# Output weights and routers' operands loaded in other stages, and an add-and-turn in one stage, in a four-layer transformer kernel

## The chip, the core and the metric

The kernel runs on one core of one Trainium2 chip. The metric is the device time of one execution in microseconds (us), as the median of several runs. The program is one launch; activations stay in the core's on-chip memory (SBUF) from the first load to the last store, and weights are read from the chip's main memory where they are needed.

## The reference

The input `x` is 2 sequences of 512 tokens with 128 features. Four layers each add an attention part and a feed-forward part to it, and each part is fed by a "conditioning" block. Cut to its frame:

```python
x = x + L0_attn(L0_cond(x, ...))      # cond: 16-head attention with a position bias
x = x + L0_ffn(L0_cond2(x, ...))      # ffn: rerouted mixture of 8 experts
x = x + L1_attn(L1_cond(x, ...))      # cond: mixture of 8 experts + a shared one; attn: linear attention
x = x + L1_ffn(L1_cond2(x, ...))      # ffn: two matmuls with a sine phase term between
x = x + L2_attn(L2_cond(x, ...))      # attn: windowed attention
x = x + L2_ffn(L2_cond2(x, ...))      # ffn: 8 experts, each token takes one
x = x + L3_attn(L3_cond(x, ...))      # attn: a stack of 4 small transformer layers
x = x + L3_ffn(L3_cond2(x, ...))      # ffn: 8 experts, each token takes up to two
```

Three of these parts end with `x + h @ W + b`, where `h` is the attention's or the hidden layer's output. Each of the 4 small layers in `L3_attn` is

```python
x = x + self_attention(layer_norm(x, ln1_g[i], ln1_b[i]), Wq[i], Wk[i], Wv[i], Wo[i], bo[i])
h = layer_norm(x, ln2_g[i], ln2_b[i])
x = x + (gelu(h @ W1[i] + b1[i]) @ W2[i] + b2[i])
```

## The kernel before

A token's features lie either along a row (`X`, `Y`: 128 partitions x 8 tiles x 128) or down a column (`cols`, `Z`: 128 features x 1024 tokens). TensorE turns one form into the other with 8 transposes of 128x128.

The program is a list of **stages** run one after the other (`program`). A stage (`Stage`) owns its buffers and semaphores and holds one block, in which every engine has its own piece of code. A block ends when all engines, SyncE (SP) included, have come to its end. After it GpSimd (POOL) clears the stage's semaphores one by one, while the other engines go on. The order within an engine is the order of the code; nothing is scheduled. Names in a trace begin with the stage: `l1a_o_y` is the tile `y` of stage `l1a_o`. The end of a block is line L90. The stages that matter here:

- **Output products** (`columns_out`; stages `l1a_o`, `l1f_o`, `l2a_o`): SP starts the load of the weights and of the bias, TensorE and VectorE (DVE) wait for both, then TensorE multiplies (L1823) and DVE adds the bias (L1832) and the products (L1836) to `X`.
- **Add, then turn**, twice: `add_columns` (`l0s`, `l2s`) turns the feed-forward output to rows (L280) and adds it to `X` (L290). The next stage, `rows_to_columns` (`l0t`, `l2u`), turns `X` to columns (L250) and copies them out, half on DVE (L257), half on ScalarE (ACT, L262). In `l0s` SP also starts nine loads for the next experts (L1351 to L1359).
- **Routed experts** (`routed_mlps`; `l2f`, `l3f`): SP starts three small loads for the router (weights, bias, second biases; L1991 to L1993), then three per expert (L1995 to L1997). TensorE runs ten filler matmuls (`keep_busy`, L130), waits for the small loads, computes the logits (L2037) and begins the first expert (`up(0)`, L2014) when that expert's three loads have landed.
- **Layered attention** (`layered_attention`): a loop of 4 turns over a norm (`l3a_ln1`; both norms show as `l3a_ln`), the attention (`mixed_heads`, `l3a_mix`), a second norm and the hidden layer. The first norm also loads everything that the attention needs, the parts of `Wo` (`wog`, `wol`) and `bo` too, through `ahead`, and SP waits in the norm's block until all has landed (`wait_ahead`). In `mixed_heads` POOL normalises the scores in 16 steps (`normalise`, L2743), and adds `bo` to `Y` ahead of the first of them (L2746). TensorE turns the normalised scores (`turn`, L2588).

Of the kernel before, what the change touches and what calls it, by code (L numbers as in the profile page):

```python
# [12 lines left out]
F32 = mybir.dt.float32  # L13
# [3 lines left out]
ALU = mybir.AluOpType  # L17
# [3 lines left out]
P = 128  # L21
# [1620 lines left out]
def linear_attention(nc, name, I, pre, x_cols, X, C):  # L1642
# [3 lines left out]
    with ExitStack() as ctx:  # L1646
# [11 lines left out]
        outT = sb("outT", [P, TOK])  # L1658
        with Stage(nc, name + "_qkv") as st:
# [53 lines left out]
        with Stage(nc, name + "_feat") as st:  # L1713
# [6 lines left out]
            jobs += [(kT[:, t * P:(t + 1) * P], bd[:, :, :], kf[:, t, :]) for t in range(NT)]  # L1720

# [75 lines left out]
        columns_out(nc, name + "_o", outT, I[pre + "w_out"], X, I[pre + "b_out"])  # L1797


def columns_out(nc, name, x_cols, w, X, bias, K=1, held=None):  # L1800


    with Stage(nc, name) as st:
        ws, bs = held or (st.sb("w", [P, K, D]), st.sb("b", [P, D]))
        n_loads = 0 if held else 32
        y = st.ps("y", [P, NT, D])
        loaded, y_ready, chain = (st.sem(x) for x in ("loaded", "y_ready", "chain"))
        block = st.block()

        @block.sync  # L1810
        def _(sp):
# [16 lines left out]
        def _(dve):  # L1828
            link = Chain(dve, chain)
            if n_loads:  # L1830
                dve.wait_ge(loaded, n_loads)
# [7 lines left out]
def phase_ffn(nc, name, I, pre, x_cols, X, C, early):  # L1839
# [8 lines left out]
    with ExitStack() as ctx:  # L1848
        hidT = ctx.enter_context(nc.sbuf_tensor(f"{name}_hidT", [P, FCH, TOK], F32))
        with Stage(nc, name + "_h") as st:  # L1850
# [17 lines left out]
            @block.sync  # L1868
            def _(sp):
                sp.dma_start(w1[:, :], I[pre + "W1"]).then_inc(loaded, 16)  # L1870
                for n, v in enumerate(("b1", "quantum_phases", "quantum_weights_real", "quantum_weights_imag")):
                    sp.dma_start(vec[:, n, :], I[pre + v]).then_inc(loaded, 16)
                early(sp)

# [73 lines left out]
        columns_out(nc, name + "_o", hidT, I[pre + "W2"], X, I[pre + "b2"], K=FCH)  # L1948


def routed_mlps(nc, name, x_cols, I, router, w1, b1, w2, b2, func, top, capacity, c_scratch, dst, C, early=None):
# [7 lines left out]
    with Stage(nc, name) as st:  # L1959
# [16 lines left out]
        loaded, lt_out, b2_out, b2_in, lt_in, logits, chain, shifted, expd, mask_ready, counted = (  # L1976
            st.sem(x) for x in ("loaded", "lt_out", "b2_out", "b2_in", "lt_in", "logits", "chain", "shifted", "expd",
# [29 lines left out]
        def _(pe):  # L2007
# [26 lines left out]
            keep_busy(pe, ps[:, 0, :], C, 10)  # L2034
            pe.wait_ge(loaded, 48)
            for h in range(B):
                pe.matmul(ps[0:E, 3 + 4 * h, :], wr[:, :], x_cols[:, h * N:(h + 1) * N], start=True, stop=True)\  # L2037
                    .then_inc(lt_out, 1)
            pe.transpose(ps[:, 6, 0:E], b2s[:, :], C.ident[0:E, 0:E]).then_inc(b2_out, 1)
# [1069 lines left out]
```

## Time and profile before

| | |
|---|---|
| median of 3 runs | 2311.59 us (2309.07 to 2314.17) |
| the profiled execution | 2310.52 us |
| its span, first to last instruction | 2308.7 us |
| TensorE's mean granted clock in it | 0.919 of 2.4 GHz |
| busy in the span | TensorE 85%, DVE 52%, ACT 43%, POOL 30% |

The 1.8 us between span and time lie around the program. TensorE's clock has two levels, 2.4 GHz (granted clock 1.00) and 1.2 GHz (0.50). Fillers are matmuls whose result nobody reads.

### The profile page before, as it was taken

The page shows a single profiled execution, that of the slowest core. Times are in us where ns is not written, and L with a number is a line of the kernel's source. Part 1 is how long each engine was busy: PE and PEld are TensorE (multiplying, and loading weights), DVE is VectorE, ACT ScalarE, POOL GpSimd, SP SyncE. Part 2 cuts the span into 40 slices and gives each one's busy share as a digit, 9 for nine tenths or more (in the row PEclk, how much of TensorE's full clock was granted, in tenths as well). Part 3 has the DMA queues.
Part 4 walks back from the last instruction along what each step waited for, and adds up shares of the span by engine and source line. Part 5 has one row for each costly group of instructions (what it writes and reads, how often), then busy time and mean ns, then how long its engine had stood idle before and what let it go on. Part 6 is the DMA issues. An engine that isn't in the chain of part 4 may idle for free. (4 is left out here: it accounts for less than half of the span.)

```text
span 2308.7 us, 33650 instructions
## 1 busy us (share of the span) xinstructions
PE 1969.1 (85%) x10772; PEld 1076.5 (47%) x10772; DVE 1210.5 (52%) x3367; ACT 984.4 (43%) x2474; POOL 687.7 (30%) x761
## 2 busy tenths in 40 slices
PE   3799879987998866899488889979898797799898
PEld 2455535544564333456245634435455453455543
DVE  4677547746755554674754641154435343777311
ACT  1466236625644221664223524334434342566233
POOL 0177100007843200873030021134223140376011
PEclk8799979998999997899798989989979988899999
DMA  2730020003300001320100014000000004300220
GB/s 52 183 68 1 5 75 1 1 12 108 92 21 2 18 4 36 101 70 1 29 9 11 2 34 133 1 6 2 15 10 6 16 8 84 103 2 1 73 76 10
DMA packets 86027, 85.56 MB, mean 37 GB/s; under 512 B 23314, under 2 KB 62898, under 8 KB 85874
## 3 DMA queue, kind: packets, MB, share of 16 engines
q1 hardware_dynamic: 85874, 83.70, 12.9%
q8 instruction: 75, 1.23, 0.2%
q14 instruction: 78, 0.64, 0.1%
HBM read 82.96 MB, written 16.42 MB: 43 GB/s over the span
## 5 line engine op out<-in xcount | busy, mean ns | idle before, releaser
L117 ACT ACT_TABLE_LOAD x40 | 51.3, 1283 | 228.4 <-PEq L90 228.3
L801 ACT ACTIVATE l0b_at_S<-l0b_at_S,l0b_at_nmax 128x513 f32<-128x513 f32 (+3 forms) x128 | 71.2, 557 | 54.3 <-DVE l0b_at_nmax L845 38.5
L801 ACT ACTIVATE l1b_at_S<-l1b_at_S,l1b_at_nmax 128x513 f32<-128x513 f32 (+3 forms) x128 | 71.1, 556 | 54.1 <-DVE l1b_at_nmax L845 39.4
L801 ACT ACTIVATE l0c_at_S<-l0c_at_S,l0c_at_nmax 128x513 f32<-128x513 f32 (+3 forms) x128 | 71.1, 556 | 46.3 <-DVE l0c_at_nmax L845 30.4
L801 ACT ACTIVATE l3b_at_S<-l3b_at_S,l3b_at_nmax 128x513 f32<-128x513 f32 (+3 forms) x128 | 71.1, 556 | 45.7 <-DVE l3b_at_nmax L845 32.1
L801 ACT ACTIVATE l0a_at_S<-l0a_at_S,l0a_at_nmax 128x512 f32<-128x512 f32 (+3 forms) x128 | 71.0, 555 | 43.7 <-DVE l0a_at_nmax L845 43.6
L845 DVE CUSTOM_DVE_ANT_0 l0b_at_S<-l0b_at_psS,l0b_at_S,l0b_nnull 128x512 f32<-128x512 f32 (+3 forms) x128 | 65.0, 546 | 45.3 <-PE l0b_at_psS L735 33.5
L845 DVE CUSTOM_DVE_ANT_0 l1b_at_S<-l1b_at_psS,l1b_at_S,l1b_nnull 128x512 f32<-128x512 f32 (+3 forms) x128 | 65.0, 546 | 45.1 <-PE l1b_at_psS L735 33.6
L677 POOL TENSOR_TENSOR l0b_at_S<-l0b_at_bias,mask_bk 128x1024 f32<-128x1024 f32 (+1 forms) x64 | 87.8, 1406 | 0.0
L677 POOL TENSOR_TENSOR l1b_at_S<-l1b_at_bias,mask_bk 128x1024 f32<-128x1024 f32 (+1 forms) x64 | 87.8, 1405 | 0.0
L677 POOL TENSOR_TENSOR l3b_at_S<-l3b_T,mask_bf 128x1024 f32<-128x1024 f32 (+1 forms) x64 | 87.7, 1405 | 0.0
L677 POOL TENSOR_TENSOR l0c_at_S<-l0c_T,mask_bf 128x1024 f32<-128x1024 f32 (+1 forms) x64 | 87.7, 1403 | 0.0
L845 DVE CUSTOM_DVE_ANT_0 l0c_at_S<-l0c_at_psS,l0c_at_S,l0c_nnull 128x512 f32<-128x512 f32 (+3 forms) x128 | 65.1, 547 | 37.2 <-PE l0c_at_psS L735 32.7
L845 DVE CUSTOM_DVE_ANT_0 l3b_at_S<-l3b_at_psS,l3b_at_S,l3b_nnull 128x512 f32<-128x512 f32 (+3 forms) x128 | 65.0, 547 | 36.8 <-PE l3b_at_psS L735 32.3
L2743 POOL TENSOR_TENSOR l3a_mix_Pm<-l3a_mix_Pm,l3a_mix_rinv 128x512 f32<-128x512 f32 (+1 forms) x64 | 59.2, 931 | 68.2 <-DVE l3a_mix_rinv L2792 68.0
L845 DVE CUSTOM_DVE_ANT_0 l0a_at_S<-l0a_at_psS,l0a_T 128x512 f32<-128x512 f32 (+3 forms) x128 | 57.4, 487 | 41.2 <-PE l0a_at_psS L735 41.0
L2697 ACT ACTIVATE l3a_mix_Pm<-l3a_mix_ps,l3a_mix_nmax 128x256 f32<-128x256 f32 (+1 forms) x128 | 56.0, 445 | 41.9 <-DVE l3a_mix_nmax L2785 41.9
L2083 ACT ACTIVATE l2f_hid<-l2f_ps,l2f_b 128x512 f32<-128x512 f32 x64 | 44.0, 687 | 66.7 <-PE l2f_ps L2014 66.7
L2083 ACT ACTIVATE l3f_hid<-l3f_ps,l3f_b 128x512 f32<-128x512 f32 x64 | 43.7, 687 | 65.6 <-PE l3f_ps L2014 65.6
L2025 PE MATMUL l3f_ps<-l3f_hid,l3f_w 128*128 128x512 f32 x128 | 65.2, 593 | 2.7 <-DVE Z L2145 1.4
L2014 PE MATMUL l2f_ps<-Z,l2f_w 128*128 128x512 f32 x128 | 65.4, 594 | 1.4 <-DMA l2f_w<-in_L_ffn_W 1.4
L2014 PE MATMUL l3f_ps<-cols,l3f_w 128*128 128x512 f32 x128 | 65.5, 594 | 0.0
(1133 smaller groups left out, 4909.5 us busy)
## 6 DMA issues: line engine op xcount, KB each, us to landing
bias_copies_l0c<-bias_table_l0c SPq DMA_DIRECT2D x1, 5112.0 KB, 27.3
bias_copies_l0a<-bias_table_l0a SPq DMA_DIRECT2D x1, 5112.0 KB, 29.0
bias_copies_l3b<-bias_table_l3b SPq DMA_DIRECT2D x1, 5112.0 KB, 28.8
l0c_T<-bias_copies_l0c SPq DMA_DIRECT2D x4, 1024.0 KB, 9.1
l0a_T<-bias_copies_l0a SPq DMA_DIRECT2D x4, 1024.0 KB, 8.5
l0b_at_bias<-in_fside_16xSxS SPq DMA_DIRECT2D x16, 256.0 KB, 3.7
l1b_at_bias<-in_fside_16xSxS SPq DMA_DIRECT2D x16, 256.0 KB, 3.8
l2f_w<-in_L_ffn_W SPq DMA_DIRECT2D x16, 256.0 KB, 4.2
```

The costliest lines, as they stand in the source:

```text
L117: act.activation(st.sb(f"table_{func.name}{n}", [P, 1])[:, :], x, func, scale=0.0)
L677: pool.tensor_tensor(S[:, s % 2, qt, :, 1:1 + n], plain, mask[:, None, b * N:b * N + n].to_broadcast([P, 2, n]), ALU.add)\
L801: act.activation(x, x, ACT.Exp, bias=nmax[:, s % 2, qt, h:h + 1], scale=-1.0, accum_out=rsum[:, s % 2, qt, h:h + 1]).then_inc(probs, 1)
L845: dve.tensor_tensor_reduce(out=S[:, s % 2, qt, h, 1:1 + n], in0=psS[:, i % 2 * 2 + h, 0:n], in1=add, scale=-1.0, scalar=nnull[:, b * TPB + ...
L2014: pe.matmul(ps[:, j % 3, :], w1s[:, e, f * P:(f + 1) * P], x_cols[:, h * N:(h + 1) * N], start=True, stop=True).then_inc(h_out, 1)
L2025: last = pe.matmul(ps[:, 4 + e % 2 * B + h, :], w2s[:, e, f, :], hid[:, j % 4, :], start=f == 0, stop=f == FCH - 1, skip_group_check=True)
L2083: act.activation(hid[:, j % 4, :], ps[:, j % 3, :], func, bias=b1s[:, e, f:f + 1]).then_inc(h_in, 1)
L2697: act.activation(Pm[:, i % 4, h, lo:2 * P], ps[:, pair * 2 + h, lo:2 * P], ACT.Exp, bias=nmax[:, i % 4, h:h + 1], accum_out=rsum[:, i % 4, ...
L2743: pool.tensor_tensor(x, x, rinv[:, i % 4, :].unsqueeze(2).to_broadcast([P, 2, 2 * P - lo]), ALU.mult)\
```

## The change

It has four parts.

- `columns_out` no longer loads anything. `output_loads` names the two loads, and SP starts them in an earlier stage of the same part: `l1a_feat`, `l1f_h`, `l2a_at`.
- The routers' three small operands live in buffers of the whole program (`RouterLoads`). They are loaded in `l2t`, two stages ahead of `l2f`, and in `l3t`, just ahead of `l3f`. The ten fillers are gone.
- The loads of `Wo` and `bo` move from the first norm to `mixed_heads`. POOL adds `bo` after its 14th normalising step, TensorE waits for the weights before its first output product.
- `add_and_turn` replaces the two pairs of stages `l0s`/`l0t` and `l2s`/`l2u`. For the second pair `cols` and `Z` change roles in what follows.

```diff
+def add_and_turn(nc, name, cols, rows, out_cols, ident, early=None):
+    with Stage(nc, name) as st:
...
+            for t in range(NT):
+                last = pe.transpose(turned[:, t, :], cols[:, t * P:(t + 1) * P], ident[:, :])
+                if t % TPB == TPB - 1:
+                    last.then_inc(turned_ready, 1)
+            for t in range(NT):
+                if t % TPB == 0:
+                    pe.wait_ge(summed, t // TPB + 1)
+                last = pe.transpose(back[:, t, :], rows[:, t, :], ident[:, :])
+                if t % TPB == TPB - 1:
+                    last.then_inc(back_ready, 1)
...
+                dve.tensor_tensor(part, part, turned[:, h * TPB:(h + 1) * TPB, :], ALU.add).then_inc(summed, 1)
+            dve.wait_ge(back_ready, 2)
+            dve.tensor_copy(out_cols[:, N:2 * N], back[:, TPB:NT, :])
...
+            act.wait_ge(back_ready, 1)
+            act.activation(out_cols[:, 0:N], back[:, 0:TPB, :], ACT.Copy)
...
+            ahead = output_loads(wo, bo, I[pre + "w_out"], I[pre + "b_out"])
+
+            @block.sync
+            def _(sp):
+                st.load_ahead(sp, ahead)
+                st.wait_ahead(sp, ahead)
...
-            if not held:
-                sp.dma_start(ws[:, :, :], w.rearrange("(c p) n -> p c n", p=P)).then_inc(loaded, 16)
-                sp.dma_start(bs[:, :], row_to_all(bias, D)).then_inc(loaded, 16)
...
-            if n_loads:
-                pe.wait_ge(loaded, n_loads)
...
+    def start(self, sp, router, bias, b2):
+        sp.dma_start(self.router[:, :], router).then_inc(self.small_in, 16)
+        sp.dma_start(self.bias[:, :], column(bias, E)).then_inc(self.small_in, 16)
+        sp.dma_start(self.b2s[:, :], b2).then_inc(self.small_in, 16)
+        self.n += 48
...
-            keep_busy(pe, ps[:, 0, :], C, 10)
-            pe.wait_ge(loaded, 48)
+            R.wait(pe)
...
                     pe.wait_ge(go_in, B)
+                    st.wait_ahead(pe, late)
...
             for i in range(STEPS):
                 normalise(i)
+                if i == 13:
+                    st.wait_ahead(pool, late)
+                    pool.tensor_tensor(Y[:, :, :], Y[:, :, :], bo[:, None, :].to_broadcast([P, NT, D]), ALU.add)\
+                        .then_inc(bias_in, 1)
```

How the instructions move, as the two programs' lists show. SP's queue in one turn of the layered attention's loop, from the last two loads of `wg` on (`L76` is a load of `load_ahead`, a second `L90` ends the attention's block):

```order
 L76 DMA l3a_wg<-in_L_attn_Wq 128x64
 L76 DMA l3a_wg<-in_L_attn_Wk 128x64
+L90 UNCONDITIONAL_BRANCH
+L2625 UNCONDITIONAL_BRANCH
+L76 ISA
+L76 DMA l3a_bo<-in_L_attn_bo 128x128
 L76 ISA
 L76 DMA l3a_wog<-in_L_attn_Wo 64x128
+L76 REGISTER_ALU
 L76 DMA l3a_wol<-in_L_attn_Wo 16x128
 L76 ISA
```

The norm's block now ends after seven of the former thirteen loads, and the rest follow in the next block, `bo` first.

POOL's queue in `l3a_mix` before, from the second run of prefix sums on:

```order
L2764 TENSOR_TENSOR l3a_mix_cum<-l3a_mix_cum 64x2x65 x3
L2743 TENSOR_TENSOR l3a_mix_Pm<-l3a_mix_Pm,l3a_mix_rinv 128x512 x2
L2770 TENSOR_TENSOR l3a_ctxs<-l3a_mix_cum,l3a_own 64x448 x2
L2775 TENSOR_TENSOR l3a_ctxs<-l3a_ctxs,l3a_mix_rk 64x2x448
L2743 TENSOR_TENSOR l3a_mix_Pm<-l3a_mix_Pm,l3a_mix_rinv 128x512 x3
```

and the same place after the change:

```order
L2836 TENSOR_TENSOR l3a_mix_cum<-l3a_mix_cum 64x2x65 x3
L2813 TENSOR_TENSOR l3a_mix_Pm<-l3a_mix_Pm,l3a_mix_rinv 128x512 x2
L2842 TENSOR_TENSOR l3a_ctxs<-l3a_mix_cum,l3a_own 64x448 x2
L2847 TENSOR_TENSOR l3a_ctxs<-l3a_ctxs,l3a_mix_rk 64x2x448
L2813 TENSOR_TENSOR l3a_mix_Pm<-l3a_mix_Pm,l3a_mix_rinv 128x512
L2820 TENSOR_TENSOR Y<-Y,l3a_bo 128x1024
L2813 TENSOR_TENSOR l3a_mix_Pm<-l3a_mix_Pm,l3a_mix_rinv 128x512 x2
```

The addition of `bo` now stands between the last three normalising steps, and no longer ahead of all sixteen.

TensorE's queue after the last expert product of `l0f`, before:

```order
L90 UNCONDITIONAL_BRANCH
L277 UNCONDITIONAL_BRANCH
L280 MATMUL l0s_turned<-ident,Z 128x128 x8
L90 UNCONDITIONAL_BRANCH
L247 UNCONDITIONAL_BRANCH
L250 MATMUL l0t_turned<-ident,X 128x128 x8
L90 UNCONDITIONAL_BRANCH
L1421 UNCONDITIONAL_BRANCH
L1459 MATMUL l1c_ps<-experts_gcol,experts_group 8x2
```

and after the change:

```order
L90 UNCONDITIONAL_BRANCH
L283 UNCONDITIONAL_BRANCH
L286 MATMUL l0s_turned<-ident,Z 128x128 x8
L292 MATMUL l0s_back<-ident,X 128x128 x8
L90 UNCONDITIONAL_BRANCH
L1462 UNCONDITIONAL_BRANCH
L1500 MATMUL l1c_ps<-experts_gcol,experts_group 8x2
```

The two sets of transposes stand in one block, with no end of a block between them.

## Rows read from the trace of the kernel before

**Rows 1.** The page, part 1: busy time, share of the span, instructions

```profile
PE 1969.1 (85%) x10772; PEld 1076.5 (47%) x10772; DVE 1210.5 (52%) x3367; ACT 984.4 (43%) x2474; POOL 687.7 (30%) x761
```

**Rows 2.** Timeline around `l1a_o`: start, duration, engine, instruction, idle before and its releaser

```profile
872.73 1.22 DVE L1832 TENSOR_TENSOR X<-X,l1a_o_b 128x1024 f32<-128x1024 f32 x1 [3.87 <-DMA l1a_o_b<-in_L_attn_b_out]
...
877.56 1.64 DVE L170 BATCH_NORM_STATS2 l1b_ln_stats<-X 128x6 f32<-128x128 f32 x8 [0.30 <-PEq L90]
```

**Rows 3.** Timeline around `l1f_o`

```profile
1147.45 2.25 ACT L1939 ACTIVATE l1f_hidT<-l1f_h_h 128x1024 f32<-128x1024 f32 x2 [0.21 <-DVE l1f_h_h L1913]
...
1153.47 9.38 PE L1823 MATMUL l1f_o_y<-l1f_o_w,l1f_hidT 128*128 128x128 f32 x64 [24.16 <-DMA l1f_o_b<-in_L_ffn_b]
```

**Rows 4.** Timeline around `l2a_o`

```profile
1326.13 0.20 ACT L2401 ACTIVATE l2a_OT<-l2a_at_psO 128x32 f32<-128x32 f32 x1 [0.55 <-PE l2a_at_psO L2362]
...
1330.50 3.79 PE L1823 MATMUL l2a_o_y<-l2a_o_w,l2a_OT 128*128 128x128 f32 x16 [4.41 <-DMA l2a_o_b<-in_L_attn_bo]
```

**Rows 5.** Timeline from `l0s` to `l1c`; SPq is SP issuing a load

```profile
767.54 0.44 SPq L1359 DMA_DIRECT2D experts_down<-in_L_cond_w_down  x1
...
768.73 1.94 PE L250 MATMUL l0t_turned<-ident,X 128*128 128x128 f32 x8 [4.14 <-PEq L90]
...
771.60 0.19 PE L1459 MATMUL l1c_ps<-experts_gcol,experts_group 64*8 64x2 f32 x2 [0.93 <-PEq L90]
```

**Rows 6.** Timeline from `l2s` to `l3c`

```profile
1497.20 1.28 DVE L290 TENSOR_TENSOR X<-X,l2s_turned 128x512 f32<-128x512 f32 x2 [0.96 <-PE l2s_turned L280]
...
1502.28 0.19 PE L1459 MATMUL l3c_ps<-experts_gcol,experts_group 64*8 64x2 f32 x2 [0.93 <-PEq L90]
```

**Rows 7.** Timeline: end of `l3a_ln1`, first work of `l3a_mix` in turn one

```profile
1548.70 0.33 SPq L76 DMA_DIRECT2D l3a_wg<-in_L_attn_Wk  x1
...
1551.77 0.78 ACT L226 ACTIVATE l3a_xc<-l3a_ln_turned,l3a_ln_s,l3a_ln_g 128x512 f32<-128x512 f32 x1 [4.04 <-PE l3a_ln_turned L236]
...
1555.35 1.28 ACT L117 ACT_TABLE_LOAD   x1 [2.81 <-PEq L90]
```

**Rows 8.** Timeline: the same table load in turns two, three and four

```profile
1648.73 1.28 ACT L117 ACT_TABLE_LOAD   x1 [2.82 <-PEq L90]
...
1747.76 1.28 ACT L117 ACT_TABLE_LOAD   x1 [2.46 <-PEq L90]
...
1840.65 1.28 ACT L117 ACT_TABLE_LOAD   x1 [2.19 <-PEq L90]
```

**Rows 9.** Loads by size and median us from issue to landing

```profile
l3a_wg<-in_L_attn_Wk SPq DMA_DIRECT2D x4, 32.0 KB, 1.7
```

**Rows 10.** Timeline: first products of `l3a_mix` in turns one and two

```profile
1555.39 3.67 PE L2654 MATMUL l3a_mix_ps<-l3a_xc,l3a_wl 128*128 128x512 f32 x8 [3.72 <-PEq L90]
...
1648.77 5.37 PE L2654 MATMUL l3a_mix_ps<-l3a_xc,l3a_wl 128*128 128x512 f32 x8 [3.74 <-PEq L90]
```

**Rows 11.** Timeline: POOL and TensorE in `l3a_mix`, turn one

```profile
1555.88 2.36 POOL L2746 TENSOR_TENSOR Y<-Y,l3a_bo 128x1024 f32<-128x1024 f32 x1 [12.11 <-SPq L90]
...
1596.59 3.03 POOL L2743 TENSOR_TENSOR l3a_mix_Pm<-l3a_mix_Pm,l3a_mix_rinv 128x512 f32<-128x512 f32 x3
...
1601.04 0.60 PE L2588 MATMUL l3a_mix_ps<-ident,l3a_mix_Pm 128*128 128x128 f32 x4
```

**Rows 12.** Timeline: start of `l2f`

```profile
1376.64 2.32 PE L130 MATMUL l2f_ps<-filler,identb 128*128 128x512 bf16 x10 [0.93 <-PEq L90]
...
1377.69 0.35 SPq L1995 DMA_DIRECT2D l2f_w<-in_L_ffn_W  x1
...
1382.34 1.12 PE L2014 MATMUL l2f_ps<-Z,l2f_w 128*128 128x512 f32 x2 [1.41 <-DMA l2f_w<-in_L_ffn_W]
```

**Rows 13.** Timeline: start of `l3f`

```profile
2176.45 4.42 PE L130 MATMUL l3f_ps<-filler,identb 128*128 128x512 bf16 x10 [0.93 <-PEq L90]
```

**Rows 14.** Windows, turns two and three: length; busy PE, PEld, DVE, ACT, POOL; clock; DMA

```profile
1638.20:1737.60 99.40, 86.24 (x514) 50.26 (x514) 40.40 (x128) 38.00 (x102) 29.13 (x29) 0.85 0.04 9
1737.60:1830.50 92.90, 79.72 (x514) 45.70 (x514) 40.14 (x128) 38.01 (x102) 29.11 (x29) 0.93 0.05 10
```

More of the change, by code:

```diff
@@ L275, in _, with add_columns @@
                 early(sp)
+        @block.tensor
+        def _(pe):
+            for t in range(NT):
[8 more added lines that the diff above has]
+                    last.then_inc(back_ready, 1)
+        @block.vector
+        def _(dve):
+            for h in range(B):
+                dve.wait_ge(turned_ready, h + 1)
+                part = rows[:, h * TPB:(h + 1) * TPB, :]
+                dve.tensor_tensor(part, part, turned[:, h * TPB:(h + 1) * TPB, :], ALU.add).then_inc(summed, 1)
+            dve.wait_ge(back_ready, 2)
+            dve.tensor_copy(out_cols[:, N:2 * N], back[:, TPB:NT, :])
+        @block.scalar
+        def _(act):
+            act.wait_ge(back_ready, 1)
+            act.activation(out_cols[:, 0:N], back[:, 0:TPB, :], ACT.Copy)
+def add_columns(nc, name, cols, rows, ident, add=True):
+    with Stage(nc, name) as st:
+        turned = st.ps("turned", [P, NT, P])
+        turned_ready = st.sem("turned_ready")
+        block = st.block()
         @block.tensor
@@ L1946, in _, with __init__, sb, wait @@
                 relu(FCH - 1)
-        columns_out(nc, name + "_o", hidT, I[pre + "W2"], X, I[pre + "b2"], K=FCH)
-def routed_mlps(nc, name, x_cols, I, router, w1, b1, w2, b2, func, top, capacity, c_scratch, dst, C, early=None):
+        columns_out(nc, name + "_o", hidT, w2, X, b2, K=FCH)
+class RouterLoads:
+    def __init__(self, nc, ctx, life):
+        def sb(n, shape):
+            return ctx.enter_context(nc.sbuf_tensor("routed_" + n, shape, F32))
+        self.router, self.bias, self.b2s = sb("router", [P, E]), sb("bias", [E, 1]), sb("b2s", [E, D])
+        self.small_in, self.n = life.sem("routed_small_in"), 0
+    def start(self, sp, router, bias, b2):
[3 more added lines that the diff above has]
+        self.n += 48
+    def wait(self, eng):
+        eng.wait_ge(self.small_in, self.n)
+def routed_mlps(nc, name, x_cols, R, w1, b1, w2, func, top, capacity, c_scratch, dst, C, early=None):
     FCH = w1.shape[2] // P
@@ L2295, in windowed_attention, with _ @@
             block = st.block()
+            ahead = output_loads(wo, bo, I[pre + "Wo"], I[pre + "bo"])
+            @block.sync
+            def _(sp):
+                st.load_ahead(sp, ahead)
+                st.wait_ahead(sp, ahead)
             @block.gpsimd
@@ L2559, in mixed_heads, with _ @@
         block = st.block()
+        @block.sync
+        def _(sp):
+            st.load_ahead(sp, late)
+            st.wait_ahead(sp, late)
         def first(t):
```

93 lines of the change are left out of this document (45 added, 48 removed).

## The prediction

> **What bounds the kernel now.** I read the page first. TensorE is busy for 85% of the span [rows 1], but no engine is the bound throughout: the program is a row of stages, and between two of them nothing is hidden. So I read the timeline at each boundary that the change touches, for three things: when the last result of a stage is there, when the next stage's first work starts, and what released it. Where nothing but the end of a block lies between, the gap is 0.30 us: DVE in `l1b_ln` starts 0.30 us after its last work in `l1a_o` [rows 2]. Everything above 0.30 us at such a place is waiting on the path, because no engine has other work.
>
> The profiled execution took 2310.5 us (a span of 2308.7 and 1.8 around it), 1.1 below the median of the runs. All sums go against 2310.5.
>
> **Output products, three places.** The loads start only when the stage starts, and TensorE and DVE wait for both. In `l1a_o` DVE, which made the last piece of `outT` itself, stands idle for 3.87 us [rows 2]. In `l1f_o` the last `hidT` is ready at 1147.45 + 2.25 = 1149.70 and the products start at 1153.47, 3.77 later [rows 3]. In `l2a_o` it is 1326.13 + 0.20 = 1326.33 against 1330.50, 4.17 later [rows 4]. With the operands there, 0.30 is left of each: 3.57 + 3.47 + 3.87 = 10.9 us saved. The bias addition (1.22 us, rows 2) runs beside the first products as before: sixteen of them take 3.79 us [rows 4], half of them 1.9. In the earlier stages the loads are SP's only work, or stand ahead of nine loads for a later stage. They must land before the host stage ends. I take them as free there, since those stages compute for tens of us and a load here is on the path for at most 4.2 [rows 4].
>
> A sentence from outside the sum: the Trainium skill (DMA: Bandwidth & Descriptors, the section on the anatomy of one DMA on the GpSimd path) fits a load's time as about 2.0 us fixed plus bytes by 436 GB/s, mostly the wait for the write's receipt. An estimate by it, for a 64 KB load, is 2.2 us per place and 6.5 in all. The gaps of rows 2 to 4 are nearly twice that, and the trace decides.
>
> **Add and turn, two places.** In `l0s` the block cannot end before SP has issued its ninth load at 767.54 + 0.44 = 767.98. TensorE's next work, the turn of `l0t`, starts at 768.73, and `l1c` starts at 771.60 [rows 5]. In the new stage the second turn is done while SP still issues, so `l1c` starts where `l0t` did: 771.60 - 768.73 = 2.9 us saved.
> In `l2s` there is no SP work. DVE's two additions take 1.28 us, the first ending at 1497.84 [rows 6]. The second turn follows it. Eight transposes take 1.94 us at the lower clock [rows 5], and half that at the upper. The last copy is about 0.7 (half a row tile, like an addition), then 0.30. That gives 1497.84 + 1.94 + 0.7 + 0.3 = 1500.8 with the lower clock and 1499.8 with the upper, but not before the second addition ends at 1498.48 and half a turn, a copy and a block's end follow, 1500.0. Against 1502.28 the gain is 1.5 to 2.3; I take 1.8, near the middle, since TensorE's clock there is not certain.
>
> **Loads of `Wo` and `bo`, four turns.** ACT's last work in the norm ends at 1552.55, and its first in the attention starts at 1555.35 [rows 7]. The idle times of the four turns are 2.81, 2.82, 2.46 and 2.19, in sum 10.28 [rows 7, 8]. All of it is SP waiting for loads. In the changed kernel the last load in this block is the second `wg`, issued at 1548.70 and landed 1.7 later [rows 7, 9], so at 1550.4, 2.1 us before ACT is done. The norm's own arithmetic becomes the bound, and of each gap 0.30 is left: 10.28 - 1.20 = 9.1 us saved.
> The six loads now go out at the start of `l3a_mix`. They are wanted 40 us later, so the waits on them cost nothing. The moved addition of `bo` is another thing. It takes 2.36 us [rows 11]. Ahead of the first normalising step it cost nothing, since POOL was idle for 12.11 us [rows 11]. Now it stands after step 13. The last three steps ran from 1596.59 to 1599.62, 1.01 each. With the addition, step 14 ends at 1596.59 + 1.01 + 2.36 + 1.01 = 1600.97, and TensorE turned its scores at 1601.04 [rows 11]. That fits by less than 0.1 us. What waits behind it: step 15, TensorE's last two turns, the values, the output product of the second half. I take 0, and bound it by 0 and by the whole addition, 4 x 2.36 = 9.4.
>
> **Routers, two places.** With three loads fewer ahead of it, the first expert load is issued at the stage's start and not 1.05 us later, at 1377.69 [rows 12]. The first expert product of `l2f` was released by a load [rows 12], so it moves by those 1.05 us, not by the whole wait for the router. For `l3f` I take the same. Together 2.1 us.
> Against it stands the clock. In `l3f` the ten fillers took 4.42 us, in `l2f` 2.32 [rows 12, 13]: `l3f` started at the lower clock, and the fillers used that time up while the loads came. Without them the router's own matmuls run there, then TensorE idles until the first expert's weights land, and so the rise comes later, perhaps in the middle of the expert products. What this costs no row shows for this place. The nearest are rows 14: turn two spent 0.15 x 2 = 30% of 99.4 us at the lower clock, turn three 14% of 92.9, so 17 us more of it made 6.5 us, 0.38 for each. Bounds: nothing, and 7 us more of the lower clock at both places, 5.3. I take 3 in sum, more for `l3f`.
>
> This is where the Trainium skill speaks against the change: TensorE: Matmul & The Clock Gate, in the section on what is actually happening in its clock gate, says that the throttled state is the default and activity releases it. By that rule taking ten matmuls out of an idle stretch is a loss by itself. The gap in the rows between 4.42 and 2.32 agrees with it. What it would be worth is the rival on the routers below.
>
> **The clock after the norm.** Turns two to four started their first products at the lower clock, 5.37 us against 3.67 in turn one [rows 10], after TensorE had idled 3.7. With 2.5 us less idle, most of these falls should go. Two of three give 2 x 1.7 = 3.4 us; bounds 0 and 5.1.
>
> **Sum.** 10.9 + 2.9 + 1.8 + 9.1 + 2.1 - 3 + 3.4 = 27.2 us. 2310.5 - 27.2 = 2283.3, and 2284 for the median, which lies 1.1 above the profiled execution.
>
> **The rivals.**
> *The gain of the clock stays away, the routers pay.* The first products stay slow (3.4 less) and the routers cost their bound (2.3 more): 2284 + 5.7 = 2290. For it: where TensorE idles is what changes, and rows 14 show that equal work differs by 6.5 us through the clock. Against: there is less idle time at nine places and more at two.
> *The addition of `bo` is on the path.* The margin of less than 0.1 us [rows 11] is used up, and each turn of the loop pays up to 2.36: 2284 + 9.4 = 2293. For it: POOL works without a pause there. Against: in turns where TensorE is at the lower clock it comes later and the margin grows.
> *The loads were not what held the stages.* If something else, such as POOL's semaphore clearing, kept the next stage back, `columns_out` and the norms would give half: 2284 + 10 = 2294. Against: the releaser in rows 2 to 4 is the bias load itself.
> *Slower than before.* The late addition leaves TensorE idle in each turn, its clock falls there, and the rest of the attention and the second norm run at the lower level as in turn two. Price per turn 2.36 + 6.5 [rows 11, 14], in four turns 35.4: 2284 + 35.4 = 2319. It turns the result from where a turn loses more than 27 / 4 = 6.8 us, which the addition alone can't do; it needs the fall of the clock in all four. Turn two had that fall without the addition, so it is partly in the time before already.
>
> **How the numbers follow.** The likeliest case, all waits gone and a clock as I take it, has 0.75 and a range of its own from 2277 to 2290. The clock rival has 0.10, the addition on the path 0.07, the loads that held nothing 0.04, slower 0.02, and 0.02 is left for a change that comes out within 0.2%, about 4.6 us, which is what a measurement of this kernel can tell from no change. The range goes from 2276, where nothing is paid for the fillers and all three falls after the norm go, with some luck of the clock elsewhere, to 2294, which takes in the first three rivals. Faster 0.95, same 0.03, slower 0.02.
>
> **What would show it.** In the changed profile: 0.3 us between the last result and the first product in `l1a_o`, `l1f_o`, `l2a_o`; `l1c` 5.0 to 5.5 us after the first transpose of `l0s`; no L250 work in the two merged places; about 0.3 us of idle ACT ahead of the table load in each turn; first products of 3.7 us in most turns; POOL's L2820 done before TensorE's second-to-last turn begins. I am wrong if the gaps are still 2 us or more, if TensorE waits for POOL near the end of `l3a_mix`, or if the first experts of `l3f` run at 0.50 for long.

## The result and the profile after

The changed kernel took 2274.7 us (median of 4 executions, 2267.3 to 2276.8) against 2310.3 of the kernel before, run beside it: ratio 0.984, interval 0.983 to 0.985. The forecast was 2284 with a range from 2276 to 2294. The direction and the places of the gain were right; the gain was 35.6 us where 27 had been worked out, and the median lies 1.3 us below the range.

The profiled execution is the one of 2267.3, 7 us below the median; that matters below. Its page, part 1, against [rows 1]:

```profile
PE 1930.5 (85%) x10693; PEld 1060.3 (47%) x10752; DVE 1208.5 (53%) x3367; ACT 984.6 (43%) x2474; POOL 688.1 (30%) x761
```

TensorE is busy for 38.6 us less. Three things make that up: 20 fillers are gone, its clock was 0.934 in place of 0.919, and part of it is only the record. Of the 79 matmuls fewer (10693 against 10772) the change takes out 20, the weight loads being 20 fewer too; the other 59 are fillers whose weight loads this trace has and whose matmuls it lacks. So the busy times of TensorE in the traces of before and after are not compared below; lengths and clocks are.

The timeline at the output products (start, duration, engine, instruction, idle before and its releaser), to be laid beside [rows 2 to 4]:

```profile
862.25 0.69 DVE L1842 TENSOR_TENSOR l1a_outT<-l1a_kv_psN,l1a_kv_den 128x512 f32<-128x512 f32 x1
863.49 2.90 PE L1864 MATMUL l1a_o_y<-l1a_wo,l1a_outT 128*128 128x128 f32 x12 [5.48 <-PEq L90]
...
1138.30 2.25 ACT L1983 ACTIVATE l1f_hidT<-l1f_h_h 128x1024 f32<-128x1024 f32 x2 [0.21 <-DVE l1f_h_h L1957]
1140.85 9.16 PE L1864 MATMUL l1f_o_y<-l1f_w,l1f_hidT 128*128 128x128 f32 x64 [19.45 <-PEq L90]
...
1312.26 0.20 ACT L2464 ACTIVATE l2a_OT<-l2a_at_psO 128x32 f32<-128x32 f32 x1 [0.55 <-PE l2a_at_psO L2425]
1312.76 3.75 PE L1864 MATMUL l2a_o_y<-l2a_wo,l2a_OT 128*128 128x128 f32 x16 [0.54 <-PEq L90]
```

From the last input to the first product there are 0.55, 0.30 and 0.30 us, and the releaser is the end of the block (L90), no longer a load.

The stage `l0s` begins like this in the kernel before:

```profile
763.53 1.06 PE L280 MATMUL l0s_turned<-ident,Z 128*128 128x128 f32 x8 [0.93 <-PEq L90]
```

The merged stage `l0s`, against that row and [rows 5], and then `l2s`, against [rows 6]:

```profile
760.59 1.07 PE L286 MATMUL l0s_turned<-ident,Z 128*128 128x128 f32 x8 [0.93 <-PEq L90]
...
762.00 1.25 PE L292 MATMUL l0s_back<-ident,X 128*128 128x128 f32 x8 [0.34 <-DVE X L301]
...
764.61 0.44 SPq L1400 DMA_DIRECT2D experts_down<-in_L_cond_w_down  x1
...
765.79 0.19 PE L1500 MATMUL l1c_ps<-experts_gcol,experts_group 64*8 64x2 f32 x2 [2.53 <-PEq L90]
...
1480.81 1.28 DVE L301 TENSOR_TENSOR X<-X,l2s_turned 128x512 f32<-128x512 f32 x2 [0.97 <-PE l2s_turned L286]
...
1483.84 0.19 PE L1500 MATMUL l3c_ps<-experts_gcol,experts_group 64*8 64x2 f32 x2 [1.03 <-PEq L90]
```

In `l0s` the second turn is done at 763.3, SP issues its ninth load until 765.05, and `l1c` starts 5.20 us after the first transposes; before it was 771.60 - 763.53 = 8.07. In `l2s` the next stage starts 3.03 us after the additions do.

The end of the norm and the first products in turns one, two and three, against [rows 7, 8, 10]:

```profile
1531.75 0.78 ACT L226 ACTIVATE l3a_xc<-l3a_ln_turned,l3a_ln_s,l3a_ln_g 128x512 f32<-128x512 f32 x1 [4.13 <-PE l3a_ln_turned L236]
1532.78 1.28 ACT L117 ACT_TABLE_LOAD   x1 [0.26 <-PEq L90]
...
1621.59 1.28 ACT L117 ACT_TABLE_LOAD   x1 [0.26 <-PEq L90]
1621.63 1.95 PE L2724 MATMUL l3a_mix_ps<-l3a_xc,l3a_wl 128*128 128x512 f32 x4 [1.18 <-PEq L90]
...
1709.29 6.32 PE L2724 MATMUL l3a_mix_ps<-l3a_xc,l3a_wl 128*128 128x512 f32 x8 [1.17 <-PEq L90]
```

ACT is idle for 0.26 us in all four turns, 1.04 in sum where it was 10.28. TensorE is idle for 1.18 us and no longer 3.1 to 3.7. The eight first products take 3.67 us in turns one, two and four, and 6.32 in turn three, where the clock is at its lower level for most of them. Before, they took 3.67, 5.37, 5.37 and 5.17. So two of the three slow starts are gone.

POOL's late addition of `bo`, against [rows 11]:

```profile
1573.55 2.34 POOL L2820 TENSOR_TENSOR Y<-Y,l3a_bo 128x1024 f32<-128x1024 f32 x1
...
1575.85 2.03 POOL L2813 TENSOR_TENSOR l3a_mix_Pm<-l3a_mix_Pm,l3a_mix_rinv 128x512 f32<-128x512 f32 x2
1577.00 0.60 PE L2657 MATMUL l3a_mix_ps<-ident,l3a_mix_Pm 128*128 128x128 f32 x4
...
1578.33 0.60 PE L2657 MATMUL l3a_mix_ps<-ident,l3a_mix_Pm 128*128 128x128 f32 x4
```

POOL's last step ends at 1577.88 and TensorE's last turn starts at 1578.33 without a wait in front of it: in this turn the addition fits.

Then the four turns of `l3a_mix`, each from its first product to the norm that follows (length; busy PE, PEld, DVE, ACT, POOL; granted clock; DMA). The kernel before:

```profile
1555.40:1613.40 58.00, 52.34 (x430) 34.37 (x431) 25.87 (x63) 25.51 (x84) 26.77 (x28) 0.93 0.00 1
1648.70:1712.80 64.10, 58.46 (x430) 38.17 (x430) 26.07 (x63) 25.63 (x83) 26.78 (x28) 0.82 0.00 0
1747.80:1805.70 57.90, 52.27 (x430) 33.78 (x430) 25.89 (x63) 25.59 (x83) 26.76 (x28) 0.94 0.00 0
1840.70:1900.10 59.40, 53.78 (x430) 35.38 (x430) 25.96 (x63) 25.59 (x83) 26.76 (x28) 0.90 0.00 0
```

and the changed kernel:

```profile
1532.80:1588.80 56.00, 49.30 (x424) 33.26 (x431) 25.90 (x63) 25.52 (x84) 26.73 (x28) 0.97 0.01 4
1621.60:1676.40 54.80, 48.10 (x424) 32.48 (x431) 25.90 (x63) 25.53 (x84) 26.73 (x28) 1.00 0.01 2
1709.30:1768.20 58.90, 52.23 (x424) 34.23 (x430) 25.98 (x63) 25.59 (x84) 26.72 (x28) 0.93 0.01 2
1802.60:1857.40 54.80, 48.10 (x424) 32.47 (x430) 25.88 (x63) 25.52 (x83) 26.73 (x28) 1.00 0.01 2
```

DVE, ACT and POOL are busy for the same time in all eight turns. The length follows the granted clock (the third number from the end) to within about 1 us: 54.8 us at 1.00, 57.9 to 58.9 at 0.93 and 0.94, 64.1 at 0.82. Before, the four took 239.4, in this execution 224.5: 14.9 of its 43.2 us of difference in span lie here, where the forecast had 3.4. What the rest of the program lost, 2308.7 - 239.4 = 2069.3 against 2265.5 - 224.5 = 2041.0, is 28.3 us, where the forecast had 27.2 - 3.4 = 23.8.

### The profile page after: what moved, and what is told of

It reads as the page before. It is cut to its first block and busy times, and to the rows that moved or that the text cites. A ratio compares the mean times of both kernels' runs of the same rounds, so it can differ in the third digit from the quotient of the medians.

```text
span 2265.5 us, 33549 instructions
## 1 busy us (share of the span) xinstructions
PE 1930.5 (85%) x10693; PEld 1060.3 (47%) x10752; DVE 1208.5 (53%) x3367; ACT 984.6 (43%) x2474; POOL 688.1 (30%) x761
## 5 line engine op out<-in xcount | busy, mean ns | idle before, releaser
L2813 POOL TENSOR_TENSOR l3a_mix_Pm<-l3a_mix_Pm,l3a_mix_rinv 128x512 f32<-128x512 f32 (+1 forms) x64 | 59.3, 931 | 151.8 <-DVE l3a_mix_rinv L2864 151.5
L886 DVE CUSTOM_DVE_ANT_0 l1b_at_S<-l1b_at_psS,l1b_at_S,l1b_nnull 128x512 f32<-128x512 f32 (+3 forms) x128 | 65.1, 547 | 44.6 <-PE l1b_at_psS L776 32.7
```

What stands on the lines that cost most here:

```text
L886: dve.tensor_tensor_reduce(out=S[:, s % 2, qt, h, 1:1 + n], in0=psS[:, i % 2 * 2 + h, 0:n], in1=add, scale=-1.0, scalar=nnull[:, b * TPB + ...
L2813: pool.tensor_tensor(x, x, rinv[:, i % 4, :].unsqueeze(2).to_broadcast([P, 2, 2 * P - lo]), ALU.mult)\
```

## The experiments

**Theory.** The waits were sized rightly; what was sized wrongly is TensorE's clock in `l3a_mix`, which a shorter idle time in the norm favours. **Rivals.** The extra comes from another part of the change (the output products and merged stages, the routers, POOL's place for `bo`), or the first executions were a lucky draw. All kernels ran beside the kernel before.

**Each part alone.** First the late loads of the layered attention:

```diff
-                              (wg[:, 1, :], matrix("Wk")[:, LW:D]), (wog[:, :], matrix("Wo")[LW:D, :]),
...
+            mixed_heads(nc, name + "_mix", xc, Y, wl, wv, wg, wol, wog, bo, vl, vg, ctxs, own, C,
+                        ((bo[:, :], row_to_all(row("bo"), D)), (wog[:, :], matrix("Wo")[LW:D, :]),
```

> The kernel before with one part of the change: the loads of Wo and bo go out in l3a_mix, and POOL adds bo after its 14th normalising step. Theory (the clock in l3a_mix is what the sum had too small): the norm's four gaps give 9.3 us, and the shorter idle time keeps TensorE at the upper level in l3a_mix, so the whole gain is 16 to 21 us and little of l3a_mix is at 0.50. Rival (this part is worth what the forecast has, and the rest came from other parts): 9 to 13 us, with l3a_mix as slow as before.

Measured: 2297.0 (2285.3 to 2304.4, nine executions) against 2310.2, ratio 0.994 (0.992 to 0.996): 13.2 us, of which the norm's gaps explain 9.2. It lies at the top of the rival's 9 to 13 and below the theory's 16 to 21, and its trace sides with the rival: the four turns of `l3a_mix` still took 236.0 us, 3.4 less than before. In turns one, two and three the clock fell in the same place. Turn one in three windows:

```profile
1550.50:1575.40 24.90, 23.01 (x176) 14.64 (x176) 13.97 (x32) 14.07 (x46) 10.79 (x10) 1.00 0.03 7
1575.40:1585.60 10.20, 10.14 (x59) 6.25 (x57) 3.23 (x8) 2.90 (x12) 2.55 (x5) 0.50 0.01 2
1585.60:1609.70 24.10, 20.43 (x199) 13.96 (x197) 8.81 (x24) 8.69 (x27) 13.46 (x13) 1.00 0.00 1
```

The fall at the start of the turn is gone in all four turns (first products of 3.67 us each), as forecast. In its place the clock falls 25 us in, for 10.2 us, with TensorE busy 23.01 of the 24.9 us ahead. The forecast had looked at the first products alone. Outside `l3a_mix` this kernel took 2295.3 - 236.0 = 2059.3, which is 10.0 less than before. That is near the 9.2 of the loads partly by luck: 2.2 of it lie ahead of `l0s`, where this kernel is the same as the one before (761.31 against 763.53), and 7.7 in the loop itself.

**The same with `bo` early.** The load of `bo` goes first in the norm, and POOL adds it ahead of its first step, as before. Against the kernel of the late loads:

```diff
+                       ahead=((bo[:, :], row_to_all(row("bo"), D)), (wl[:, 0, :, 0:HD], local("Wq")),
...
+            pool.tensor_tensor(Y[:, :, :], Y[:, :, :], bo[:, None, :].to_broadcast([P, NT, D]), ALU.add)\
+                .then_inc(bias_in, 1)
             for i in range(STEPS):
                 normalise(i)
-                if i == 13:
-                    st.wait_ahead(pool, late)
-                    pool.tensor_tensor(Y[:, :, :], Y[:, :, :], bo[:, None, :].to_broadcast([P, NT, D]), ALU.add)\
-                        .then_inc(bias_in, 1)
```

> The same, but bo is loaded first of all in the norm and POOL adds it ahead of its first normalising step, as before. Theory: the clock does not depend on where POOL adds, so the time is that of the run with the late addition within 3 us. Rival (the attention got faster because POOL's 2.4 us no longer stand ahead of the first scores): this one keeps only the 9 to 10 us of the norm's gaps and is 5 us or more slower than the other.

Measured: 2298.5 (2295.8 to 2304.8), ratio 0.995 (0.994 to 0.996), so 1.4 us from the one before, with intervals that overlap. Where POOL adds is worth nothing that can be measured. The rival on POOL's place falls, for the gain as for the loss. The trace says the same more sharply: where the clock falls 25 us in for 10.2 us, a turn takes 59.3, 59.3 and 59.4 us here, and 59.2 and 59.3 with the late addition. Its four turns sum to 241.0 us, more than before's 239.4. So neither trace of the shorter norm alone shows the gain in `l3a_mix` that the theory wanted.

**Output products and merged stages.** Both parts of the change, nothing else:

```diff
+            ahead = output_loads(wo, bo, I[pre + "w_out"], I[pre + "b_out"])
...
+        add_and_turn(nc, "l0s", Z, X, cols, C.ident, early=lambda sp: W.grouped(sp, "l1c", I, "L1_cond_"))
```

> The kernel before with the output products' loads in earlier stages and the two merged add-and-turn stages, nothing else. Theory: these parts give what the gaps showed, 10.9 + 4.7 = 15.6 us, and 14 to 18 with what the clock does. Rival (the extra gain is here): 20 us or more.

Measured: 2292.7 (2290.7 to 2293.2), ratio 0.993 (0.991 to 0.994), 17.5 us. In the traces, outside `l3a_mix`, it is 2069.3 - (2291.4 - 237.7) = 15.6 us, the very sum of the five terms. One pair of executions can't be that exact, since the program ahead of `l0s` alone differs by more between traces (below), but the gain of the medians, 17.5 us (14 to 20 by the interval), leaves the rival's 20 or more hardly any room. The extra gain is not here.

**Routers.** The loads ahead, the fillers out:

```diff
-            keep_busy(pe, ps[:, 0, :], C, 10)
-            pe.wait_ge(loaded, 48)
+            R.wait(pe)
```

> The kernel before with the routers' operands loaded ahead and without the ten fillers, nothing else. By the sum: 2.1 us of issue time saved against 3 us of clock, so 1 us slower, bounds 2 us faster and 3 us slower. The profile of the changed kernel showed l3f no shorter and l2f about 1 us shorter, so I expect 0 to 2 us faster. Rival (the fillers' removal is the extra gain): 5 us or more faster.

Measured: 2309.6 (2307.9 to 2316.0), ratio 1.000 (0.999 to 1.001), 0.6 us less by the medians. The forecast had 0.9 us slower; nothing that can be measured is what came, and the rival of 5 us falls. The three partial gains, 13.2 + 17.5 + 0.6 = 31.3 us, are within the width of their intervals of the whole, 35.6.

**The changed kernel again.**

> The changed kernel itself once more, for more executions and a second trace. Theory (the gain beyond the waits is the clock in l3a_mix, which differs between executions): the median stays within 3 us of 2274.7, and in this trace the four turns of l3a_mix differ among themselves by 2 to 5 us according to where the granted clock is 0.50. Rival (the extra is structural): all four turns are near 55 us again.

Measured: 2283.5 (2275.6 to 2287.1), ratio 0.988 (0.986 to 0.990), almost the forecast, and 9 us from the first median for the same kernel. The expectation of 2274.7 +- 3 fell. The one on the trace held in kind: the turns differ, and by 8.2 us where 2 to 5 were expected. Its four turns of `l3a_mix`:

```profile
1535.90:1590.70 54.80, 48.09 (x424) 32.48 (x431) 25.87 (x63) 25.50 (x84) 26.71 (x28) 1.00 0.01 4
1623.70:1683.50 59.80, 53.15 (x424) 34.93 (x430) 25.95 (x63) 25.61 (x83) 26.69 (x28) 0.90 0.01 2
1716.30:1779.30 63.00, 56.48 (x424) 37.09 (x432) 26.48 (x64) 25.68 (x84) 26.77 (x28) 0.83 0.01 2
1812.00:1871.30 59.30, 52.45 (x424) 34.86 (x430) 25.96 (x63) 25.63 (x84) 26.76 (x28) 0.91 0.01 2
```

In sum 236.9, against 224.5 in the first trace, while the rest, 2277.8 - 236.9 = 2040.9, is within 0.1 us of the first trace's 2041.0. Where do two turns of one execution part? Turns one and three, cut at the same places, 12 and 25 us in:

```profile
1535.90:1547.90 12.00, 10.66 (x65) 7.20 (x67) 3.84 (x8) 5.08 (x13) 0.61 (x1) 1.00 0.05 13
1547.90:1560.90 13.00, 11.87 (x110) 7.45 (x109) 10.11 (x25) 9.07 (x33) 10.16 (x9) 1.00 0.00 1
1560.90:1578.90 18.00, 15.34 (x162) 10.42 (x166) 9.45 (x26) 10.14 (x36) 13.86 (x16) 1.00 0.01 2
...
1716.30:1728.30 12.00, 10.66 (x65) 7.20 (x67) 3.83 (x8) 5.08 (x13) 0.61 (x1) 1.00 0.04 11
1728.30:1741.30 13.00, 11.87 (x110) 7.45 (x109) 10.11 (x25) 9.07 (x33) 10.16 (x9) 1.00 0.00 0
1741.30:1759.30 18.00, 17.30 (x107) 10.58 (x109) 6.11 (x16) 6.72 (x25) 6.94 (x12) 0.53 0.00 0
```

TensorE did the same to the hundredth of a us for 25 us, at the full clock both times. Then it kept it in turn one and was at 0.53 for 18 us in turn three. What stands in these 25 us does not decide alone whether the clock falls.

**Fillers in the norm, waits left in.** The kernel before, with one line behind the turn in `l3a_ln1`:

```diff
+            if after:
+                keep_busy(pe, spare[:, :], keep, after)
```

with `after` at 12.

> The kernel before with twelve more fillers behind the turn in l3a_ln1, so that TensorE works through most of its 3.7 us of waiting; the waits themselves stay. Theory (the idle time brings the clock down at the start of l3a_mix): no first products at 0.50 in turns two to four, and 3 to 6 us less in all, less if the clock falls later in l3a_mix instead, as it did 25 us in with the late loads alone. Rival (the clock is not moved by this idle time): within 1 us of the kernel before.

Measured: 2303.2 (2294.3 to 2314.8, twelve executions) against 2310.6, ratio 0.997 (0.995 to 0.999). The four turns, with the waits of the loads left in:

```profile
1558.10:1616.00 57.90, 51.23 (x424) 34.70 (x430) 25.98 (x63) 25.50 (x83) 26.79 (x28) 0.92 0.01 1
1651.00:1705.80 54.80, 48.09 (x424) 32.46 (x430) 25.88 (x63) 25.52 (x83) 26.76 (x28) 1.00 0.00 0
1742.00:1798.20 56.20, 49.58 (x424) 33.23 (x430) 25.88 (x63) 25.48 (x83) 26.76 (x28) 0.97 0.00 0
1834.30:1892.40 58.10, 51.32 (x424) 34.42 (x432) 25.88 (x64) 25.57 (x84) 26.78 (x28) 0.93 0.00 0
```

227.0 in sum and not 239.4, and no first product at the lower clock (3.67 us in each turn). This is the direct test of the mechanism: with nothing changed but TensorE's idle time in the norm, the median falls by 7.4 us (2.5 to 11 by the interval), more than the 3 to 6 expected of this run and the 3.4 of the forecast. How much of that lies in the attention is less sure, for there is one trace: its turns are 12.4 us shorter, and the rest of it, 2301.0 - 227.0 = 2074.0, is 4.7 longer than before, 2.2 of them ahead of `l0s`. Turn two, with POOL's addition at the old place, takes 54.8 us at 1.00, as in the changed kernel with the late one: the addition costs nothing.

**Fillers at the routers.** Ten of them back in the changed kernel, at the old place:

```diff
+            keep_busy(pe, ps[:, 0, :], C, 10)
             R.wait(pe)
```

> The changed kernel with the ten fillers back ahead of the routers' products, in l2f and l3f. By the sum: the router's products then come 2.3 us later in l2f and 4.4 later in l3f, but both wait less for the first expert's weights; the clock price of 3 us is won back: 0 to 3 us faster. Rival (the fillers were worth nothing): within 1 us, or slower by what they take.

and ten behind the router's products:

```diff
             pe.transpose(ps[:, 6, 0:E], R.b2s[:, :], C.ident[0:E, 0:E]).then_inc(b2_out, 1)
+            keep_busy(pe, ps[:, 0, :], C, 10)
             up(0)
```

> The changed kernel with ten fillers between the routers' products and the first expert product, where TensorE waits for weights (about 2 us idle in each place, while ten fillers take 2.3 us at the upper clock and up to 4.5 at the lower). Theory: up to 2 us faster, from l3f, where the first six expert products ran at 0.50. Rival: fillers at the lower clock are longer than the wait, so the first expert starts later and the time is the same or up to 2 us more.

Measured: 2277.7 (2267.3 to 2288.1), ratio 0.986 (0.984 to 0.989), and 2278.6 (2273.5 to 2284.1), ratio 0.986 (0.984 to 0.988), beside 0.988 (0.986 to 0.990) of the changed kernel. The three can't be told apart, so neither theory is borne out by a gain, and no cost of the fillers can be measured either.

**Fillers in the attention.** 22 of them where TensorE waits for another engine, three of the five groups behind an added wait (`o_in`), for example

```diff
             def global_heads(b):
                 if b:
+                    pe.wait_ge(o_in, 6)
+                    fill(6)
                     pe.wait_ge(go_in, b)
```

first in the changed kernel, then in the kernel before, with the changed kernel beside them.

> The changed kernel with 22 more fillers in l3a_mix, each group where TensorE waits for another engine (four ahead of the second scores, three ahead of the second contexts, four and six around the linear heads, five behind the last product). Theory (what sets the length of l3a_mix is where TensorE's clock falls, and it falls after stretches in which TensorE has pauses): turns of 54.8 to 57 us, hardly any of them at 0.50, and 8 to 15 us less than the changed kernel beside it. Rival (the falls come from elsewhere, or the fillers stand in the way): the same time or a few us more, with turns of 59 to 63 us.

> The kernel before with the same 22 fillers. Theory: what the clock costs in l3a_mix is a state of both kernels and not of the change; the four turns, 239.5 us together in the trace of before, come to 225 to 230, so 8 to 15 us less than before. Rival (with the long norm the clock falls at the start of l3a_mix whatever stands in it): 3 us or less.

> The changed kernel beside these two, for the comparison and a third trace. Outside l3a_mix the two traces so far are 28.3 us shorter than before, both. Theory: so is this one, within 2 us, and what it has more or less is the length of the four turns of l3a_mix.

Measured: 2272.9 (2270.8 to 2274.6), ratio 0.984 (0.983 to 0.985); before with fillers 2308.1 (2301.2 to 2311.3), ratio 0.999 (0.998 to 1.000); the changed kernel 2278.0 (2270.7 to 2285.8), ratio 0.986 (0.983 to 0.988). The theory's 8 to 15 us fell for both: 5.1 and 1.5. The kernel before with fillers did what its rival said, 3 us or less: the first products of its turns took 6.03, 6.11, 6.26 and 5.87 us, so with the long norm the clock falls at the start of all four, turn one included. Its turns sum to 232.7 us and the rest to 2308.1 - 232.7 = 2075.4, 6.7 less and 6.1 more than before. The first kernel's turns:

```profile
1533.90:1589.00 55.10, 52.18 (x446) 34.41 (x453) 26.00 (x63) 25.55 (x84) 26.74 (x28) 1.00 0.01 4
1623.20:1681.10 57.90, 55.02 (x446) 35.40 (x452) 25.99 (x63) 25.63 (x83) 26.73 (x28) 0.95 0.01 2
1714.20:1772.50 58.30, 55.45 (x446) 35.51 (x452) 26.00 (x63) 25.59 (x83) 26.72 (x28) 0.94 0.01 2
1806.90:1862.00 55.10, 52.17 (x446) 34.40 (x452) 26.00 (x63) 25.52 (x83) 26.73 (x28) 1.00 0.01 2
```

TensorE is 4 us busier, a turn at 1.00 is only 0.3 longer, and none is over 58.3. Two of the four are at 55.1; the other two, at 57.9 and 58.3, are over the 57 that the theory allowed, with the fall at their start (first products of 5.37 and 6.14 us). Executions lie within 4 us of each other where the changed kernel's beside it spread over 15. The trace of the changed kernel had 236.8 us in `l3a_mix` and 2276.2 - 236.8 = 2039.4 outside, as expected.

**Fillers in norm and attention.** Nine more in `l3a_ln1`:

```diff
+                keep_busy(pe, spare[:, :], keep, KEEP_NORM + more[0])
...
+                    if h:
+                        keep_busy(pe, spare[:, :], keep, more[1])
```

> The changed kernel with the 22 fillers in l3a_mix and nine more in l3a_ln1: three ahead of its turn, one between the halves, five behind it. Theory (idle time in the norm brings the clock down at the start of l3a_mix, as in turns two and three of the run with fillers in l3a_mix alone): no fall from 2 us ahead of l3a_mix to 5 us into it, turns near 55 us, and 2 to 6 us less than with the fillers in l3a_mix alone (2272.9). Rival: in turn one the norm runs at the lower clock and nine fillers more hold back its transposes, so 0 to 2 us more.

> The changed kernel beside it. If the first median, 2274.7 of four executions, was a draw from executions that lie between 2267 and 2287, this one's median is between 2274 and 2283 and single executions lie 10 us or more apart. If the kernel has a steady time that the chip sets, five executions agree within 4 us.

Measured: 2274.9 (2272.9 to 2275.7), ratio 0.984 (0.983 to 0.986), and the changed kernel beside it 2268.7 (2267.3 to 2276.1), ratio 0.983 (0.981 to 0.985). The turns with fillers:

```profile
1539.40:1594.50 55.10, 52.18 (x446) 34.40 (x453) 25.98 (x63) 25.51 (x84) 26.71 (x28) 1.00 0.02 4
1630.20:1687.30 57.10, 54.16 (x446) 35.39 (x453) 26.00 (x63) 25.53 (x84) 26.72 (x28) 0.96 0.01 2
1720.30:1775.30 55.00, 52.16 (x446) 34.36 (x452) 25.99 (x63) 25.44 (x83) 26.72 (x28) 1.00 0.01 2
1811.00:1867.90 56.90, 54.04 (x446) 35.24 (x452) 25.99 (x63) 25.50 (x83) 26.70 (x28) 0.96 0.01 2
```

No fall at the start of a turn, 224.1 us in sum, as the theory wanted. But the time did not follow. From one turn's end to the next one's start there are 1630.2 - 1594.5 = 35.7, 33.0 and 35.7 us, 104.4 together; the changed kernel beside it (turns 1533.8 to 1588.6, 1621.8 to 1681.7, 1714.4 to 1770.4, from 1803.1) needs 33.2, 32.7 and 32.7, 98.6. The 2.6 us that the fillers win in the attention are more than given back in the norms and the hidden layer, 5.8 us; another 4.3 lie ahead of `l0s` (765.86 against 761.52), where the two kernels are the same. The expected 2 to 6 us did not come: 2.0 more than with the fillers in the attention alone, which is the rival's number, though at the same ratio. Neither of the two kernels with fillers is told apart from the changed one, which beside them was 5.1 us slower and 6.2 us faster. The changed kernel's own expectations both failed: its median lies below 2274 to 2283, and its five executions spread over 8.8 us, more than 4 and less than 10.

**All executions of the changed kernel.** The four medians are 2274.7, 2283.5, 2278.0 and 2268.7. The 19 executions go from 2267.3 to 2287.1 with a median of 2275.6; ten are below 2276 and nine in the predicted range. The kernel before lay between 2303.7 and 2315.3 in all its executions. The four traces, `l3a_mix` and the rest (span less `l3a_mix`):

| trace | us | `l3a_mix` | the rest |
|---|---|---|---|
| before | 2310.5 | 239.4 | 2069.3 |
| changed, first | 2267.3 | 224.5 | 2041.0 |
| changed, second | 2279.6 | 236.9 | 2040.9 |
| changed, third | 2278.0 | 236.8 | 2039.4 |
| changed, fourth | 2267.3 | 226.7 | 2038.8 |

## Why the prediction was right in kind and too small

*Output products, 10.9.* Right. The gaps are 0.55, 0.30 and 0.30 us against the 0.30 that was taken each time, so 10.7 are saved. The kernel of these parts alone lost 15.6 us outside `l3a_mix`, with the merged stages' 4.7 in it, so no cost of the loads to the earlier stages shows. The estimate beside the sum took 64 KB for all three places; `l1f_o_w` is 256 KB in the trace. Nothing rests on it.

*Merged stages, 2.9 and 1.8.* Right: 8.07 - 5.20 = 2.87 in `l0s`. In `l2s` the additions start at 1480.81 and `l3c` at 1483.84, 3.03 us apart where [rows 6] have 5.08, so 2.05. The third trace has the same; in the second and fourth the second set of transposes ran at the lower clock (1.97 us and not 1.25) and 1.3 us were saved. The two bounds of the sum, 1.5 and 2.3, named that uncertainty.

*Loads of `Wo` and `bo`, 9.1.* Right: 10.28 - 1.04 = 9.24 by the gaps. The kernel with this part alone gained 10.0 us outside `l3a_mix`, 7.7 of them in the loop.

*POOL's addition at 0.* Right, shown three ways: no wait in the trace, 1.4 us between the two kernels that differ in its place and in that of the load of `bo`, and turns of 54.8 us with either.

*Routers, 2.1 less 3.* The size was about right, 0.9 slower forecast and no difference measured. The first expert product of `l2f` comes 4.72 us after the stage's first work and not 5.70, the 1.0 that was forecast; in `l3f` it comes 5.37 us after it and not 6.72. The price named for the fillers was real, and the sign that was named for it came. The first six expert products of `l3f` ran at the lower clock:

```profile
2138.04 2.07 PE L2071 MATMUL l3f_ps<-cols,l3f_w 128*128 128x512 f32 x2 [1.60 <-DMA l3f_w<-in_L_ffn_w]
...
2140.99 3.78 PE L2071 MATMUL l3f_ps<-cols,l3f_w 128*128 128x512 f32 x4
```

Before, the same six took 1.12 and 1.98 us. That is 2.75 us more, near the 3 of the sum, and yet `l3f` as a whole takes 125.1 us, where it took 124.9. The Trainium skill (TensorE: Matmul & The Clock Gate, on what is actually happening) says that activity releases the throttle; putting the activity back brought no time that three kernels side by side could show.

*The clock after the norm, "Two of three give 2 x 1.7 = 3.4 us; bounds 0 and 5.1".* This is the step that failed. Its count was right: in each of the four traces one turn of four still starts at the lower clock, where it was three. The first products themselves gave 2.3 to 2.5 us. What failed is the size of the term: it priced only the first products of the attention, because those were what [rows 10] showed at the lower clock. The stage's whole length was open to the clock: 239.4 - 4 x 54.8 = 20.2 us of it, and turn two alone had 9.3, which [rows 14] had shown as 0.85 over the turn. The four traces lost 14.9, 2.5, 2.6 and 12.7 us there, 8.2 in the mean. The rival "slower" had used the 6.5 us of [rows 14] for a loss, and the sum had not used them for a gain; with bounds of 0 and 15 for this term, the low end of the range would have been near 2266. How firmly this clock hangs on the norm is another matter. For it stands the run with fillers in the norm; against it, the two kernels with the shorter norm alone, whose turns sum to 236.0 and 241.0 us because the clock fell 25 us in instead.

*Outside the sum.* The rest lost 28.3 to 30.5 us in the four traces, 29.3 in the mean, against 23.8. The waits account for 10.7 + 4.9 + 9.2, or 24.8, in the first trace. From 3.5 to 5.7 us are left in the four. Part of it lies where the change touches nothing: the first transposes of `l0s` came at 763.53 before and at 760.59, 763.63, 761.97 and 761.52 after. All fifteen traces here run the same program up to that point, and it comes between 760.59 and 766.06, so an excess of this size is within what single executions differ by. How much of it the change causes through the clock is not settled.

The likeliest case was the right one in kind, all waits gone, though its own range began at 2277; none of the rivals came. The gain that was missed is 8.2 - 3.4 = 4.8 us of clock in the attention and 29.3 - 23.8 = 5.5 us in the rest, in the mean of the four traces. Where the first median fell, 1.3 us outside the range, was partly the draw: of 19 executions nine are in the range and ten below it, and two of the four medians are inside. The forecast of 2284 was still 8 us above the median of all. Two things stay open: what decides, after 25 us of identical work, whether the clock falls; and why sets of executions of one kernel have medians 15 us apart when those of the kernel before lie within 1.4 us (2309.5 to 2310.9). The later three sets ran on three chips, and no run here separates the chip from chance.

## What to carry to other kernels

Price a shorter wait of TensorE twice: the wait itself from its row, and the clock over the whole stage behind it, whose worth is at most the stage's length less its length in a turn at 1.00. Put that whole span into the range, as a gain too, but don't count on it: a fall that is removed at the start of the stage can come back in its middle. And before a gap of some us between forecast and result gets a cause, run the same kernel again and cut the trace into the stage that the clock moves and the rest: here the rest repeated to 2.2 us while that stage moved by 12.

## What the runs showed that was not expected

Two turns of one execution with the same 25 us of TensorE work (10.66 and 11.87 us busy, clock 1.00) went on at 1.00 and at 0.53. Where the clock falls is less arbitrary than whether: about 25 us into the turn, for 10 or 17 us, in eleven turns of four traces (turns one to three with the late loads alone, all four with `bo` early, turns three and four of the changed kernel's second and third traces). The attention took 54.8 to 64.1 us with the granted clock between 1.00 and 0.82, with DVE, ACT and POOL busy for the same 26, 25.5 and 27 us. The changed kernel's executions spread over 9 to 15 us, and over 3 to 4 us with the 22 fillers in the attention, without a lower median: 2272.9 and 2274.9 against 2275.6 of the changed kernel's 19. That is five executions each, and it did not carry over: the kernel before spread over 10 us with the same 22 fillers (twelve executions), and over 20 with twelve in the norm.
